# Routed experts: gate products, turn, third layer and up products in a new order, with gate and up weights released one by one

**Profiler page.** One profiled execution on the slowest core, in us unless ns is written; L12 is line 12 of the kernel. 1 busy time (PEld: TensorE's weight loads), 2 busy tenths in 40 slices (PEclk: granted clock), 3 DMA queues, 4 the chain that ended last, 5 costly groups with the idle time before them and its releaser, 6 DMA issues. The chain is left out here.

```text
span 1410.8 us, 26668 instructions
## 1 busy us (share of the span) xinstructions
PE 1247.9 (88%) x9317; PEld 704.4 (50%) x9317; DVE 1075.0 (76%) x2801; ACT 798.8 (57%) x1122; POOL 339.2 (24%) x340
## 2 busy tenths in 40 slices
PE   7899999999999999999997987289499599899993
PEld 4534444444444444444443654078156467787772
DVE  5589999999999999999981797645267655677675
ACT  4437877877877877887885451112044353235551
POOL 5410000000000000000001330276322234767652
PEclk9759999999999999999998796655699899889997
DMA  5714512212212212201110115285630000123244
GB/s 194 268 64 158 188 46 88 88 58 88 82 37 88 88 58 88 88 32 58 58 58 1 40 51 171 68 160 133 228 132 1 1 1 26 56 69 86 77 131 132
DMA packets 75052, 124.73 MB, mean 88 GB/s; under 512 B 11700, under 2 KB 46370, under 8 KB 74859
## 3 DMA queue, kind: packets, MB, share of 16 engines
q1 hardware_dynamic: 67819, 110.02, 22.8%
q0 software_dynamic: 7104, 13.02, 4.1%
HBM read 61.20 MB, written 66.29 MB: 90 GB/s over the span
## 5 line engine op out<-in xcount | busy, mean ns | idle before, releaser
L802 DVE TENSOR_REDUCE mx<-psum 128x1 f32<-128x512 f32 x1024 | 624.0, 682 | 35.4 <-PE psum L659 35.4
L758 ACT ACTIVATE probs<-psum 128x1024 f32<-128x1024 f32 x512 | 519.9, 1026 | 141.8 <-PE psum L676 141.8
L659 PE MATMUL psum<-akT,aqT 32*128 32x512 f32 x1024 | 387.0, 515 | 9.0 <-DVE mx L802 2.1
L695 PE MATMUL psum<-probs,vaug 128*32 128x256 f32 x4096 | 325.4, 396 | 0.1
L676 PE MATMUL psum<-aqT,akT 32*128 32x512 f32 x1024 | 259.2, 499 | 0.1
L659 PEld LDWEIGHTS psum<-akT,aqT 32*128 32x128 f32 x1024 | 179.0, 188 | 63.3 <-DVE mx L802 49.6
L676 PEld LDWEIGHTS psum<-aqT,akT 32*128 32x128 f32 x1024 | 96.9, 184 | 201.2 <-issue 182.3
L695 PEld LDWEIGHTS psum<-probs,vaug 128*32 128x32 f32 x4096 | 84.8, 109 | 123.6 <-ACT probs L758 60.5
L413 POOL TENSOR_TENSOR vaug<-vrows,bv_sb 128x256 f32<-128x256 f32 x16 | 11.6, 729 | 510.3 <-PE psum L695 510.3
L2129 POOL DMA_INDIRECT pair_rows<-yo,dest x78 | 77.5, 993 | 46.4 <-DVE dest L2627 31.7
L2120 POOL DMA_INDIRECT slot_rows<-slotrows,slot x64 | 62.4, 976 | 29.9 <-issue 24.9
(11 more groups left out here) (309 smaller groups left out, 1781.0 us busy)
## 6 DMA issues: line engine op xcount, KB each, us to landing
slot_rows<-pads SPq DMA_DIRECT2D x32, 585.0 KB, 4.4
pick_rows<-zeros SPq DMA_DIRECT2D x48, 256.0 KB, 2.3
yk<-pick_rows SPq DMA_DIRECT2D x8, 1536.0 KB, 7.9
aqT<-query_operands SPq DMA_DIRECT2D x16, 512.0 KB, 3.7
akT<-key_operands SPq DMA_DIRECT2D x16, 512.0 KB, 4.5
xg<-slot_rows SPq DMA_DIRECT2D x78, 65.0 KB
query_operands<-qhi SPq DMA_DIRECT2D x8, 512.0 KB
key_operands<-khi SPq DMA_DIRECT2D x8, 512.0 KB
```

What stands on the lines that cost most here:

```text
L659: last = e.matmul(bank[:], qT[g][r, i * P:(i + 1) * P], kT[g][r, c * 512:(c + 1) * 512], start=True, stop=True)
L695: last = e.matmul(ctxp[h * R:(h + 1) * R, q], vaug[g][:, kt, h, :], probs[:, (2 * k + h // 2) % SLOTS, h % 2, q], start=(kt == 0 and part ...
L758: a.activation(probs[:, n % SLOTS, :, :], scores[:, n % 2, :, :], ACT.Exp)\
L802: dve.reduce_max(mx[:, h, i, c:c + 1], bank[:], X_AXIS).then_inc(tp_free, 1)
```

**Old kernel.**

| what | value |
|---|---|
| median of 3 runs (lowest to highest) | 1410.95 us (1403.89 to 1421.31) |
| the profiled execution: its own time, span in the trace | 1412.6 us, 1410.8 us |
| mean granted TensorE clock over the span | 0.902 |
| busy share of the span: PE, VectorE, ScalarE, POOL | 88%, 76%, 57%, 24% |
| the routed experts in the trace | first turn at 915.26 us, last scatter issue ends at 998.6 us |
| granted clock in every 10 us from 910 to 990 us | 0.50 |
| DMA share from 920 to 930, 930 to 940, 940 to 950, 950 to 960 us | 0.91, 0.95, 0.87, 0.70 |

**Task.**

```python
# xb: (64 experts, 64 slots, 128), w1 and w3: (64, 88, 128), w2: (64, 128, 88), all float32
h = jax.nn.silu(jnp.einsum('ecd,eid->eci', xb, w1)) * jnp.einsum('ecd,eid->eci', xb, w3)
yb = jnp.einsum('eci,edi->ecd', h, w2)
contrib = yb[se, jnp.minimum(pos, CAP - 1)]
y = jnp.zeros_like(xf).at[tok].add(contrib * wf[:, None])
```

**Patch.** PE's round becomes gate products of g, turn of g+1, third layer of g-1, up products of g. Silu waits for the gate products alone. VectorE now scales the result of g-1 before it multiplies the hidden rows of g. The gate weights and the up weights have a semaphore each for having landed and for being free, and SP refills in the order gate of g, third layer of g-1, up of g.

```diff
@@ load of the first groups, in pick_slots
             for g in range(WB5):
+                t["w5"]["load_gate"](sp, g)
                 t["w5"]["load_up"](sp, g)
                 t["w5"]["load_down"](sp, g)
@@ pick_weights
+    def load_gate(sp, g):
+        sp.dma_start(w["up"][:, g % WB5, 0, :], t["w1T"][:, g * EG5 * I0:(g + 1) * EG5 * I0])\
+            .then_inc(w["gate_in"][g % WB5], 16)
     def load_up(sp, g):
-        for a, n in enumerate(("w1T", "w3T")):
-            sp.dma_start(w["up"][:, g % WB5, a, :], t[n][:, g * EG5 * I0:(g + 1) * EG5 * I0])\
-                .then_inc(w["up_in"][g % WB5], 16)
+        sp.dma_start(w["up"][:, g % WB5, 1, :], t["w3T"][:, g * EG5 * I0:(g + 1) * EG5 * I0])\
+            .then_inc(w["up_in"][g % WB5], 16)
@@ routed_experts, SP
-            for g in range(WB5, NGR):
-                sp.wait_ge(up, g - WB5 + 1)
-                t["w5"]["load_up"](sp, g)
-                sp.wait_ge(down, g - WB5 + 1)
-                t["w5"]["load_down"](sp, g)
+            for g in range(WB5, NGR + 1):
+                if g < NGR:
+                    sp.wait_ge(gated, g - WB5 + 1)
+                    t["w5"]["load_gate"](sp, g)
+                if g > WB5:
+                    sp.wait_ge(down, g - WB5)
+                    t["w5"]["load_down"](sp, g - 1)
+                if g < NGR:
+                    sp.wait_ge(up, g - WB5 + 1)
+                    t["w5"]["load_up"](sp, g)
@@ PE
-            def hidden_rows(g):
-                e.wait_ge(turned_sb, g + 1)
-                e.wait_ge(up_in[g % WB5], 32 * (g // WB5 + 1))
-                if g >= 2:
-                    e.wait_ge(hrd, g - 1)
-                for a in range(2):
-                    for x in range(EG):
-                        last = e.matmul(ps[2 + 2 * a + g % 2][0:I0, x * CAP:(x + 1) * CAP],
-                                        up_w[:, g % WB5, a, x * I0:(x + 1) * I0],
-                                        xT[:, g % 2, x * CAP:(x + 1) * CAP], start=True, stop=True)
-                last.then_inc(up, 1)
+            def hidden_rows(g, a):
+                if a == 0:
+                    e.wait_ge(turned_sb, g + 1)
+                    if g >= 2:
+                        e.wait_ge(hrd, g - 1)
+                e.wait_ge((gate_in, up_in)[a][g % WB5], 16 * (g // WB5 + 1))
+                for x in range(EG):
+                    last = e.matmul(ps[2 + 2 * a + g % 2][0:I0, x * CAP:(x + 1) * CAP],
+                                    up_w[:, g % WB5, a, x * I0:(x + 1) * I0],
+                                    xT[:, g % 2, x * CAP:(x + 1) * CAP], start=True, stop=True)
+                last.then_inc((gated, up)[a], 1)
@@
             turn(0)
             for g in range(NGR):
-                hidden_rows(g)
+                hidden_rows(g, 0)
+                if g + 1 < NGR:
+                    turn(g + 1)
                 if g:
                     down_rows(g - 1)
-                if g + 1 < NGR:
-                    turn(g + 1)
+                hidden_rows(g, 1)
             down_rows(NGR - 1)
@@ ScalarE
-                a.wait_ge(up, g + 1)
+                a.wait_ge(gated, g + 1)
                 if g >= 2:
                     a.wait_ge(hrd, g - 1)
                 a.activation(silu[:, g % 2, :], ps[2 + g % 2][0:I0, :], ACT.Silu).then_inc(sil, 1)
@@ VectorE
+                if g:
+                    results(g - 1)
                 dve.wait_ge(sil, g + 1)
+                dve.wait_ge(up, g + 1)
                 if g >= 2:
                     dve.wait_ge(down, g - 1)
                 dve.tensor_tensor(hid[:, g % 2, :], silu[:, g % 2, :], ps[4 + g % 2][0:I0, :], ALU.mult)\
                     .then_inc(hrd, 1)
-                if g:
-                    results(g - 1)
```

More of the change, by code:

```diff
@@ L1315, in pick_weights @@
     w = {"up": sb("w1b", [P, WB5, 2, EG5 * I0]), "down": sb("w2b", [I0, WB5, EG5 * D])}
-    w["up_in"], w["down_in"] = ([sem(f"p6_{n}_weights_{i}") for i in range(WB5)] for n in ("up", "down"))
+    w["gate_in"], w["up_in"], w["down_in"] = ([sem(f"p6_{n}_weights_{i}") for i in range(WB5)]
+                                              for n in ("gate", "up", "down"))
+    def load_gate(sp, g):
+        sp.dma_start(w["up"][:, g % WB5, 0, :], t["w1T"][:, g * EG5 * I0:(g + 1) * EG5 * I0])\
+            .then_inc(w["gate_in"][g % WB5], 16)
     def load_up(sp, g):
-        for a, n in enumerate(("w1T", "w3T")):
-            sp.dma_start(w["up"][:, g % WB5, a, :], t[n][:, g * EG5 * I0:(g + 1) * EG5 * I0])\
-                .then_inc(w["up_in"][g % WB5], 16)
+        sp.dma_start(w["up"][:, g % WB5, 1, :], t["w3T"][:, g * EG5 * I0:(g + 1) * EG5 * I0])\
+            .then_inc(w["up_in"][g % WB5], 16)
     def load_down(sp, g):
@@ L1325, in load_down @@
             .then_inc(w["down_in"][g % WB5], 16)
-    w["load_up"], w["load_down"] = load_up, load_down
+    w["load_gate"], w["load_up"], w["load_down"] = load_gate, load_up, load_down
     return w
@@ L1355, in routed_experts @@
         YB, AHEAD = 4, 5
-        up_w, down_w, up_in, down_in = (t["w5"][n] for n in ("up", "down", "up_in", "down_in"))
+        up_w, down_w, gate_in, up_in, down_in = (t["w5"][n] for n in ("up", "down", "gate_in", "up_in", "down_in"))
         xg = sb("xg5", [P, AHEAD, GT, ROW])
@@ L1364, in routed_experts @@
         sct = [sem(f"p6_rows_out_{i}") for i in range(YB)]
-        turned, turned_sb, up, sil, hrd, down, own, yrd = (sem("p6_" + n) for n in (
-            "turned", "turned_copied", "up_done", "silu_done", "hidden_ready", "down_done", "dve_steps",
+        turned, turned_sb, gated, up, sil, hrd, down, own, yrd = (sem("p6_" + n) for n in (
+            "turned", "turned_copied", "gate_done", "up_done", "silu_done", "hidden_ready", "down_done", "dve_steps",
             "y_ready"))
```

**After the run.** The kernel now needs 0.62% less time.

The kernel takes 1404.44 us (median; 1400.2 to 1411.88) where it took 1410.95 us: a ratio of 0.9938, with a 95% interval of 0.9909 to 0.9966. (The quotient of the two medians is another figure, 0.9954; it lies inside the interval.) The profiled execution of after took 1408.36 us, with a span of 1406.6 us and a mean granted clock of 0.907.

What follows compares the result with a forecast made beforehand. The prediction took POOL's row of 64 indirect DMA issues to become the bound: of at most 17.8 - 32 x 0.31 = 7.9 us, about 7.5 us is gained, so 1410.95 - 7.5 = 1403.5 us, range 1394 to 1412 us.

Steps and rivals of the forecast that it cites:

- caps the gain at 7.9 us: POOL's scatters wait 17.8 us in 32 gaps; less 0.31 us per gap, 7.9 us is all POOL can gain.
- nearly all of it: Share of POOL's possible 7.9 us expected to be gained; the stage was to end about 7.5 us sooner.
- the wait for ScalarE's copy of the turned rows: PE's 4.8 us of waits in all, to be hidden by third layer and up products between turn and gate products.
- 64.0 us of products and turns: PE's work in the stage, 39.6 + 15.5 + 8.9 us, which the change was said to leave as it is.
- 5.28 us wait for the weights of group 3: PE's single wait ahead of group 3's products; most was to go, with gate weights asked for about 5 us sooner.
- both waits: PE's 4.8 us for ScalarE's copy and 5.28 us ahead of group 3's products, which the change was to remove.
- PE could end 6 to 10 us earlier: Claimed for PE's work in the routed experts' stage once its two waits go; not all of it was to count.
- the way to a slower kernel: Earlier weights compete with gathers, turns wait for rows: 4 us slower, 1415 us; chance 0.02 of slower by over 2%.
- the results of the late groups come early enough: Claim that late groups' results reach POOL's scatters in time for nearly all of its possible 7.9 us gain.
- a higher granted clock would not lower the floor: Claim that a faster clock leaves unchanged the floor of POOL's issues, beyond whose 7.9 us of waits nothing is gained.

**Why the prediction was right in size, and where it missed.**

The main cause of the measured outcome: GpSimd (POOL) issues the stage's 64 indirect DMAs one after the other, and only what this row of issues had waited for could be gained. The change let it gain most of that, because PE's third layer of the late groups, whose results POOL scatters, now comes ahead of the next group's up products: that of group 6 started 77.15 us after the stage's first gather before and 70.70 us after it now. Before the change the scatters of the late groups waited for results, 8.2 us beyond the 0.30 us that stand between any two issues; after it they wait 1.3 us. The stretch from the first gather to the first load of the scattered rows fell from 92.24 to 85.82 us, and the time from 1410.95 to 1404.44 us, 0.9938 of before (0.9909 to 0.9966). That the row of issues is the floor was shown from both sides: with 11.6 us less of PE's product time, left out of the up products, the stretch stayed at 85.66 us; with half of the scatters left out it fell to 78.25 us. These stretches come from one profiled execution each, and two of the changed kernel gave 85.82 and 87.05 us. The times of many executions are coarser: with seven of eight up products left out they showed no gain over the kernel before (0.9991; 0.9966 to 1.0016), although the stretch was as short, and why stays open.

The forecast was 1403.5 us. Its range, 1394 to 1412 us, contains the old time as well, so that the measured time lies in it says nothing of the mechanism. Point by point:

- That POOL releases the next stage, and caps the gain at 7.9 us: right. The forecast took 7.5 us of it, the profiled execution gave 6.42 us, another one 5.2 us, the medians 6.5 us; that the medians come so near is in part luck, as the interval of the ratio reaches from 0.3% to 0.9%. What was over-sized is "nearly all of it": 1.3 us of waits remained, and the 64 issues themselves took 64.2 us instead of 63.8 us.
- That the wait for ScalarE's copy of the turned rows goes: right. PE waited 4.8 us for it in all, now 0.9 us.
- That PE keeps its 64.0 us of products and turns: not quite. They took 58.8 us (35.6 + 14.9 + 8.3), as the granted clock was 0.99 in one stretch.
- That most of PE's 5.28 us wait for the weights of group 3 goes: right as an event, and of no worth that the stretch shows once the order is new. With the new order and the old release of the weights PE still waited 4.6 us, and this wait ended with the landing of weights, as the prediction had taken it; the stretch was 85.50 us, no longer than with both parts. (The time of that kernel, 0.9977 of before with an interval of 0.9948 to 1.0006, does not settle it.) The release alone, with the old order, was worth 3.63 us. The prediction counted both waits towards one goal without asking which was needed: the order is, because it puts the third layer of a group, whose results POOL waits for, ahead of the up products of the next; with the old order POOL still waited 3.64 us ahead of one scatter. VectorE's new order was not run apart from PE's; but before the change VectorE already stood idle for 0.68 us until the third layer of group 6 was there, so what held that scatter was PE.
- That PE could end 6 to 10 us earlier: this step failed. PE's last product ended 78.07 us after the first gather instead of 80.83 us, 2.8 us earlier. A turn now comes in the middle of a round, and in front of these turns PE waited 11.4 us for gathered rows (21.5 us in all, of which 10.1 us ahead of the first, as before). The prediction had named waiting turns only as the way to a slower kernel, with weights that compete with the gathers. They came, and cost PE's slack, not POOL's; the gathers took 6.5 us from issue to landing in the median before and after, so competition with the weights is not shown. It could have been seen: the rows that PE waits for are issued by the same full POOL. That the miss did no harm is in part luck: the prediction said without a row for it that the results of the late groups come early enough. They did, as the third layer of group 6 gained 6.45 us where PE's end gained 2.8 us. With the new release of the weights alone PE even ended 77.23 us after the first gather, earlier than with the whole change, and the stretch was 88.61 us.
- That a higher granted clock would not lower the floor: borne out. With seven or four of eight up products left out the clock stayed at 0.50 through the whole stretch, which took 85.66 and 86.28 us. In the kernel after it was 0.99 for 10 us, and PE then stood 5.56 us for rows. From the windows of 10 us of the kernel after (busy us of PE, PEld, DVE, ACT and POOL with instructions, then granted clock, DMA share, GB/s):

```profile
940.00:950.00 10.00, 10.00 (x73) 8.93 (x73) 6.34 (x20) 3.09 (x6) 7.87 (x8) 0.52 0.98 224
950.00:960.00 10.00, 6.90 (x83) 6.14 (x81) 8.09 (x30) 1.70 (x4) 7.56 (x9) 0.99 0.93 245
960.00:970.00 10.00, 6.16 (x42) 5.50 (x43) 2.49 (x4) 1.71 (x3) 7.73 (x8) 0.50 0.77 163
```

POOL's column is the one to read: 7.87, 7.56 and 7.73 us of 10 us, whatever PE does, and the rest are the 0.30 us between issues. A busy share of 76 to 79% is a full engine here. The Trainium skill names this case in "Perfetto Trace Analysis", section "What 'DMA-bound' means": a kernel can be bound by the issuing engine's sequencer, when its track is solid with DMA slices. The trace agrees: 64.2 us of issues, 63 gaps of 0.30 us and 1.3 us of waits make 84.4 us of the 85.82 us, and 1.2 us lie between the end of the last issue and the load.

**What to carry to other kernels.**

Where an engine issues many small transfers one after the other, add up its row of issues, gaps included, before anything is moved on the others: its real waits are all that a new order can gain. Two savings that each seem to be worth their full size are not to be summed when one floor lies under both; here, in the profiled stretches, 3.6 and 6.7 us made 6.4 us together. Ask which result the full engine waits for, and when that one is ready, rather than when the engine that makes it is done. Judge a change of half a per cent by the stretch where it acts, because the stages ahead move by more than that from one execution to the next.

**What the runs showed of the hardware.**

The granted clock was 0.50 (1.2 GHz) in every 10 us from 910 to 990 us before the change, though PE was 93% busy in four of these eight stretches. These are two of the four:

```profile
950.00:960.00 10.00, 9.31 (x65) 8.35 (x66) 5.26 (x17) 2.42 (x4) 7.74 (x8) 0.50 0.70 161
960.00:970.00 10.00, 9.31 (x65) 8.13 (x62) 5.38 (x18) 1.82 (x3) 7.37 (x8) 0.50 0.78 167
```

PE's idle time there was one wait of 0.69 us a round. In the kernel after, PE was busy for 10.00 us of 10 us from 940 to 950 us; the clock was 0.99 in the next 10 us (2.4 GHz), and it was back at 0.50 in the 10 us in which PE waited 5.56 us for rows. The Trainium skill, "TensorE: Matmul & The Clock Gate", section "What's actually happening", says that the throttled state is the default and that activity releases it; the trace agrees in both directions.

The first gather began anywhere between 903.09 and 910.52 us in the eight traces, though the program ahead of it does the same work in all. That spread of 7.4 us is larger than the whole effect of the change.
